# Diagonal tiles of each half as one piece with one mask of 512 columns, in an attention kernel

## The edit

`PIECES` is put together anew: the four diagonal tiles of query half 0 are one piece, those of half 1 another, and each is masked by one instruction over four tiles. The other tiles make seven pieces of four, none of them masked. A head keeps nine pieces of 512 columns; its segments are 18 instead of 13. The numbers in `AT`, `V_AT` and `ONCE`, which set each engine's order, are all new; nothing else of the kernel differs. The diff is cut to the pieces and to the orders of scores, splits and products.

```diff
@@ -27,8 +27,10 @@
 
 
 
-PIECES = [[(0, 0, 4)], [(3, 3, 1), (1, 1, 3)], [(2, 2, 2), (0, 4, 2)],
-          [(1, 4, 4)], [(2, 4, 4)], [(3, 4, 4)], [(4, 4, 4)], [(6, 6, 2), (0, 6, 2)], [(7, 7, 1), (5, 5, 3)]]
+
+PIECES = [[(0, 0, 1), (1, 1, 1), (2, 2, 1), (3, 3, 1)], [(0, 1, 3), (2, 3, 1)], [(1, 2, 2), (5, 6, 2)],
+          [(0, 4, 4)], [(1, 4, 4)], [(2, 4, 4)], [(3, 4, 4)],
+          [(4, 4, 1), (5, 5, 1), (6, 6, 1), (7, 7, 1)], [(4, 5, 3), (6, 7, 1)]]
 TAKEN = [(k, j, t) for k, piece in enumerate(PIECES) for j, s0, w in piece for t in range(s0, s0 + w)]
 assert sorted((j, t) for _, j, t in TAKEN) == [(j, t) for j in range(8) for t in range(j, 8)]
 NPC = len(PIECES)
@@ -65,101 +67,101 @@
 AT = {
     "pe": {
-        "score": (-0.92, 0.35, 1.44, 1.94, 2.41, 3.03, 4.06, 5.74, 7.31, 9.9, 10.95, 13.5, 13.97, 13.97, 15.37,
-            15.37, 15.51, 15.51),
-        "pv": (5.67, 7.2, 7.91, 8.5, 8.74, 13.35, 13.35, 13.51, 14.34, 15.4, 15.53, 16.14, 16.14, 17.18, 18.73,
-            19.85, 20.68, 20.86),
...
+        "score": (-0.64, -0.27, 1, 2.9, 3.21, 5.11, 6.74, 7.02, 7.8, 9.81, 9.81, 13.07, 13.66, 14.22, 15.34, 15.77,
+            16.16, 17.28),
+        "pv": (5.22, 7.36, 7.36, 8.66, 9.55, 11.02, 13.05, 13.76, 15.25, 15.66, 17.33, 17.33, 18.23, 18.46, 18.46,
+            19.9, 23.07, 23.07),
...
     "act": {
-        "score": (0.37, 1.56, 1.75, 3.3, 3.57, 5.48, 5.91, 7.91, 9.91, 11.01, 11.66, 12.69, 13.39, 14.19, 14.98,
-            15.14, 16.79, 17.85),
-        "split": (1.67, 3.15, 3.43, 4.83, 5.82, 7.67, 7.96, 10.17, 12, 13.28, 13.28, 13.48, 13.56, 14.97, 15.41,
-            17.86, 18.06, 18.68),
...
+        "score": (-0.51, -0.16, 0.55, 2.07, 3.72, 4.33, 6.3, 6.48, 7.32, 9.86, 11.22, 11.22, 13.09, 15.04, 15.75,
+            16.21, 16.77, 17.25),
+        "split": (0.57, 0.6, 3.54, 4.06, 4.51, 6.97, 6.97, 8.27, 10.74, 11.9, 11.99, 12.55, 15.31, 16.02, 16.02,
+            17.34, 17.84, 17.84),
...
     "pool": {
-        "score": (-2.27, -1.03, 0.22, 0.67, 0.9, 3.88, 3.88, 4.05, 4.22, 5.2, 5.42, 6.2, 6.31, 8.75, 11.19, 12.89,
-            13.17, 13.82),
-        "split": (0.79, 1.55, 2.31, 3.44, 3.54, 3.91, 4.2, 4.96, 5.6, 6.37, 7.11, 12.83, 12.83, 12.83, 13.16, 14.89,
-            16.23, 16.72),
...
+        "score": (-4.11, -3.95, -2.34, 0.26, 0.26, 0.62, 0.62, 2.11, 2.74, 2.74, 4.66, 8.57, 8.57, 8.61, 10.16,
+            10.23, 11.64, 12.64),
+        "split": (-0.09, -0.09, 1.02, 1.02, 1.35, 2.31, 2.34, 2.67, 4.14, 4.14, 4.47, 5.31, 10.17, 10.46, 11.56,
+            12.59, 13.53, 14.05),
...
```

More of the change, by code:

```diff
@@ L67 @@
     "pe": {
-        "score": (-0.92, 0.35, 1.44, 1.94, 2.41, 3.03, 4.06, 5.74, 7.31, 9.9, 10.95, 13.5, 13.97, 13.97, 15.37,
-            15.37, 15.51, 15.51),
-        "pv": (5.67, 7.2, 7.91, 8.5, 8.74, 13.35, 13.35, 13.51, 14.34, 15.4, 15.53, 16.14, 16.14, 17.18, 18.73,
-            19.85, 20.68, 20.86),
-        "max": (-10.74, -10.46, -9.62, -9.31, -9.15, -9.15, -7.58, -6.74, -4.58, -4.38, -4.38, -3.97, -3.66, -2.9,
-            -2.88, -1.77, -1.11, 0.76, 1.31, 1.47, 1.8, 2.36, 2.44, 2.69),
@@ L74 @@
[L74 to L78, removed]
+        "score": (-0.64, -0.27, 1, 2.9, 3.21, 5.11, 6.74, 7.02, 7.8, 9.81, 9.81, 13.07, 13.66, 14.22, 15.34, 15.77,
+            16.16, 17.28),
+        "pv": (5.22, 7.36, 7.36, 8.66, 9.55, 11.02, 13.05, 13.76, 15.25, 15.66, 17.33, 17.33, 18.23, 18.46, 18.46,
+            19.9, 23.07, 23.07),
+        "max": (-10.61, -10.48, -10.31, -9.75, -9.29, -8.41, -7.07, -5.26, -5.17, -4.37, -3.87, -3.48, -2.34, -2.34,
+            -1.86, -1.01, -0.38, 0.07, 0.24, 0.69, 1.8, 2, 2, 3.01),
@@ L79 @@
+        "maxT": (-2.31, 5.69),
+        "qk": (-19.57, -19.32, -15.84, -15.48),
+        "zT": (18.67, 27.21),
+        "proj": (31.39,),
+        "gate": (24.52,),
     },
     "act": {
-        "score": (0.37, 1.56, 1.75, 3.3, 3.57, 5.48, 5.91, 7.91, 9.91, 11.01, 11.66, 12.69, 13.39, 14.19, 14.98,
-            15.14, 16.79, 17.85),
-        "split": (1.67, 3.15, 3.43, 4.83, 5.82, 7.67, 7.96, 10.17, 12, 13.28, 13.28, 13.48, 13.56, 14.97, 15.41,
-            17.86, 18.06, 18.68),
-        "qk": (-20.3, -19.55, -15.98, -15.98),
@@ L86 @@
-        "zT_copy": (18.85, 26.23),
-        "g_tanh": (28.74,),
+        "score": (-0.51, -0.16, 0.55, 2.07, 3.72, 4.33, 6.3, 6.48, 7.32, 9.86, 11.22, 11.22, 13.09, 15.04, 15.75,
+            16.21, 16.77, 17.25),
+        "split": (0.57, 0.6, 3.54, 4.06, 4.51, 6.97, 6.97, 8.27, 10.74, 11.9, 11.99, 12.55, 15.31, 16.02, 16.02,
+            17.34, 17.84, 17.84),
+        "qk": (-19.33, -18.94, -16.95, -16.06),
+        "zT_copy": (18.28, 27.74),
+        "g_tanh": (27.94,),
     },
     "dve": {
-        "max": (-10.6, -10.1, -9.96, -9.41, -9.36, -8.95, -8.44, -5.38, -4.78, -4.63, -4.57, -3.51, -3.08, -2.2,
-            -2.19, -0.05, 0.43, 0.58, 1.35, 1.46, 2.78, 3.24, 3.33, 3.54),
@@ L92 @@
[L92 to L96, removed]
+        "max": (-10.58, -10.51, -9.4, -8.91, -8.39, -8.3, -6.43, -6.35, -5.95, -5.4, -4.72, -4.58, -4.45, -3.98,
+            -2.73, -2.26, -1.52, -1.44, 0.03, 0.05, 1.67, 2, 2.36, 3.85),
+        "qk_lo": (-20.5, -19.89, -14.66, -14.1),
+        "z": (12.42, 15.45, 16.3, 23.27),
+        "neg_max": (-3.57, 5.37),
@@ L97 @@
+        "g_y": (23.41,),
+        "out": (30.57,),
     },
     "pool": {
-        "score": (-2.27, -1.03, 0.22, 0.67, 0.9, 3.88, 3.88, 4.05, 4.22, 5.2, 5.42, 6.2, 6.31, 8.75, 11.19, 12.89,
-            13.17, 13.82),
-        "split": (0.79, 1.55, 2.31, 3.44, 3.54, 3.91, 4.2, 4.96, 5.6, 6.37, 7.11, 12.83, 12.83, 12.83, 13.16, 14.89,
-            16.23, 16.72),
-        "g_silu": (23.02,),
-        "out": (38.15,),
+        "score": (-4.11, -3.95, -2.34, 0.26, 0.26, 0.62, 0.62, 2.11, 2.74, 2.74, 4.66, 8.57, 8.57, 8.61, 10.16,
+            10.23, 11.64, 12.64),
@@ L105 @@
+        "split": (-0.09, -0.09, 1.02, 1.02, 1.35, 2.31, 2.34, 2.67, 4.14, 4.14, 4.47, 5.31, 10.17, 10.46, 11.56,
+            12.59, 13.53, 14.05),
+        "g_silu": (21.02,),
+        "out": (36.21,),
     },
     "sp": {
[L107 to L110, removed]
+        "qk": (-45.85, -32.41, -31.14, -30.34),
+        "neg_max": (-14.83, -4.61),
+        "out": (31.04,),
+        "lo": (-35.06, -31.5, -24.76, -23.76),
@@ L115 @@
     "pe": {
-        "v": (3.96, 4.79),
+        "v": (5.99, 6.38),
     },
     "act": {
-        "v1": (5.61, 6.88),
+        "v1": (4.97, 5.08),
     },
     "dve": {
-        "v2": (5.82, 7.75),
+        "v2": (5.67, 6.57),
     },
@@ L126 @@
 ONCE = {
[14 rows of a table removed]
-        (370.46, "xT", 0, 7), (-93.4, "w_scale", 0, 0), (-33.34, "w_scale", 1, 0), (-3.84, "w_scale", 2, 0),
-        (24.93, "w_scale", 3, 0), (31.42, "w_scale", 4, 0), (50.88, "w_scale", 5, 0),
-        (75.21, "w_scale", 6, 0), (93.56, "w_scale", 7, 0)],
[10 rows of a table removed]
[L154 to L162, removed]
[14 rows of a table added]
+        (-104.36, "w_scale", 0, 0), (-42.26, "w_scale", 1, 0), (3.39, "w_scale", 2, 0),
+        (25.61, "w_scale", 3, 0), (31.41, "w_scale", 4, 0), (37.68, "w_scale", 5, 0),
+        (78.68, "w_scale", 6, 0), (91.1, "w_scale", 7, 0)],
[10 rows of a table added]
+        (-52.54, "w_max", 1, 0), (-20.75, "w_max", 2, 0), (19.99, "w_max", 3, 0), (27.75, "w_max", 4, 0),
+        (32.82, "w_max", 5, 0), (57.26, "w_max", 6, 0), (82.37, "w_max", 7, 0)],
+    "pool": [(50.2, "norm", 0, 1), (191.62, "norm", 0, 2), (343.52, "norm", 0, 3), (-120.93, "stats0", 0, 0),
+        (-88.34, "stats0", 0, 1), (44.88, "stats", 0, 1), (167.02, "stats", 0, 2), (335.39, "stats", 0, 3),
+        (-68.46, "w_scale", 0, 0), (-6.46, "w_scale", 1, 0), (-3.74, "w_scale", 2, 0),
+        (14.27, "w_scale", 3, 0), (27.72, "w_scale", 4, 0), (34.22, "w_scale", 5, 0),
+        (69.71, "w_scale", 6, 0), (89.47, "w_scale", 7, 0)],
+    "sp": [(-45.6, "w", 0, 0), (-0.29, "w", 1, 0), (9.76, "w", 2, 0), (19.93, "w", 3, 0), (39.92, "w", 4, 0),
+        (65.62, "w", 5, 0), (91.34, "w", 6, 0), (160.5, "w", 7, 0), (-21.8, "neg_max0", 0, 0)],
 }
```

## What the kernel has to compute

```python
xn = _layernorm(x)
q = einsum('bse,hde->bhsd', xn, Wq) + bq        # k and v alike
scores = einsum('bhsd,bhtd->bhst', q, k) / 8
scores = where(triu(ones, 1), -inf, scores)      # causal
att = softmax(scores) / 8
s = einsum('bhst,bhtd->bhsd', att, v).reshape(b, s, h * dh) @ proj
g = silu(xn @ quantize_int4(kernel) + bias + (xn @ a) @ b)
out = x + s * g
```

## The kernel as it stood

| | before |
|---|---|
| median of 3 runs | 935.09 us (931.32 to 939.35) |
| the profiled execution's own time | 932.67 us |
| its span in the profile | 930.9 us |
| mean granted clock of PE | 0.987 |
| PE busy | 873.6 us, 94% |
| POOL busy | 830.8 us, 89% |
| ACT busy | 802.3 us, 86% |
| DVE busy | 802.1 us, 86% |

### Profiler output for the unedited kernel

How to read it: one execution, slowest core, us unless ns; L and a number is a source line. 1 busy time by engine, 2 the same in 40 slices (tenths; PEclk the granted TensorE clock), 3 DMA queues, 4 the chain that set the end, 5 groups by cost and what they waited for, 6 DMA issues and landing times. The chain is left out here.

```text
span 930.9 us, 30679 instructions
## 1 busy us (share of the span) xinstructions
PE 873.6 (94%) x10914; PEld 640.0 (69%) x10914; DVE 802.1 (86%) x2585; ACT 802.3 (86%) x1587; POOL 830.8 (89%) x1077
## 2 busy tenths in 40 slices
PE   3799989999999998999999999899999999999986
PEld 2456666777777776777777776677777777777665
DVE  7799998999888986989988998788998889888862
ACT  2388988999989888999999997899999999998984
POOL 2078999999989999999999999999999999999995
PEclk9899999999999999999999999899999999999998
DMA  4333221333322223222223432123332223223300
GB/s 114 68 81 76 61 53 45 73 73 67 67 60 61 70 65 71 63 56 64 48 65 74 95 69 63 31 58 73 74 73 61 65 55 72 47 66 74 72 6 7
DMA packets 50936, 59.04 MB, mean 63 GB/s; under 512 B 13648, under 2 KB 26208, under 8 KB 50784
## 3 DMA queue, kind: packets, MB, share of 16 engines
q1 hardware_dynamic: 50784, 57.08, 27.3%
HBM read 4.36 MB, written 2.10 MB: 7 GB/s over the span
## 5 line engine op out<-in xcount | busy, mean ns | idle before, releaser
L505 POOL TENSOR_TENSOR p_lo<-probs,p_hi 128x512 f16<-128x512 f32 x576 | 658.8, 1160 | 10.8 <-ACT p_hi L572 6.2
L562 ACT ACTIVATE probs<-bank 128x512 f32<-128x512 f32 x576 | 338.6, 600 | 52.3 <-PE bank L905 36.4
L572 ACT ACTIVATE p_hi<-probs 128x512 f16<-128x512 f32 x576 | 356.7, 637 | 9.6 <-POOL probs L547 7.0
L927 PEld LDWEIGHTS bank<-V,p_hi 128*128 128x128 f16 x4608 | 254.0, 98 | 65.8 <-issue 8.1
L927 PE MATMUL bank<-V,p_hi 128*128 128x65 f16 (+1 forms) x4608 | 274.6, 194 | 4.3 <-POOL p_lo L505 2.5
L691 DVE CUSTOM_DVE_ANT_0 bank<-bank,causal 128x128 f32<-128x128 f32 (+3 forms) x512 | 251.2, 497 | 28.0 <-PE bank L950 20.0
L927 PE MATMUL bank<-V,p_lo 128*128 128x65 f16 x2304 | 259.7, 194 | 0.0
L904 PE MATMUL bank<-QA,KA 128*128 128x512 f16 (+3 forms) x832 | 241.4, 315 | 14.5 <-ACT probs L562 11.0
L905 PE MATMUL bank<-QB,KB 67*128 67x512 f16 (+3 forms) x832 | 253.1, 315 | 0.0
L950 PE MATMUL bank<-KA,QA 128*128 128x512 f16 (+3 forms) x768 | 227.8, 330 | 10.5 <-DMA QA<-QH 3.9
L927 PEld LDWEIGHTS bank<-V,p_lo 128*128 128x128 f16 x2304 | 213.0, 98 | 0.0
(11 more groups left out here) (120 smaller groups left out, 985.7 us busy)
## 6 DMA issues: line engine op xcount, KB each, us to landing
QA<-QH SPq DMA_DIRECT2D x128, 128.0 KB, 2.3
KA<-KH SPq DMA_DIRECT2D x64, 128.0 KB, 2.4
KB<-KH SPq DMA_DIRECT2D x64, 128.0 KB, 2.4
KA<-KL SPq DMA_DIRECT2D x64, 128.0 KB, 2.4
QB<-QL SPq DMA_DIRECT2D x64, 128.0 KB, 2.3
out_dram<-out_sb SPq DMA_DIRECT2D x32, 64.0 KB, 2.0
QB<-neg_max SPq DMA_DIRECT2D x126, 2.0 KB
x_sb<-in_L_attn_x_dram SPq DMA_DIRECT2D x3, 512.0 KB, 4.3
```

What stands on the lines that cost most here:

```text
L505: inc(pool.tensor_tensor(out=p_lo[:, (u * 2 * NPC + n) % PART_SLOTS, 0:cols], in0=probs[:, (u * 2 * NPC + n) % SLOTS, 0:cols], in1=p_hi[:, ...
L562: inc(nc.scalar.activation(probs[:, (u * 2 * NPC + n) % SLOTS, 0:cols], score_ps[n % 2][:, 0:cols], ACT.Exp, scale=1.0 / SCALE), probs_ready)
L572: inc(nc.scalar.activation(p_hi[:, (u * 2 * NPC + n) % PART_SLOTS, 0:cols], probs[:, (u * 2 * NPC + n) % SLOTS, 0:cols], ACT.Copy), p_hi_r ...
L927: last = mm(dst if v.shape[-1] == D + 1 else dst[:, 0:D], p, v, start=t // 4 in fresh, stop=x == len(products) - 1 and j == LAST_KEYS[t], ...
```

## Forecast, written ahead of the run

The prediction took PE to bound the kernel, with POOL close behind. From 935 us it took off 14 us of PE's holes and added 2 us for more matmuls: 923 us, between 906 and 942 us.

## Measured

The kernel now needs 3.0% more time.

The changed kernel takes 964.52 us (median of 3 runs, 959.61 to 965.3) against 935.09 us before: a ratio of 1.0305, 95% interval 1.0272 to 1.0338. It is slower by about 3%, some 29 us. The profiled execution has a span of 962.8 us and a mean granted clock of 0.978 for PE (930.9 us and 0.987 before).

The account below looks back on a forecast made before the run.

Parts of the forecast that it names:

- the scenario for the other side: Each unit: new step order and longer mask open ACT-POOL waits, PE idle about 0.5 us; 950 us; chance of slower 0.15.
- POOL's work: Masks on POOL: one of 512 columns takes about 663 ns, saving 0.68 us a head, 44 us over 64 heads.
- PE's holes: PE's idle time, some 23 us between 45 and 850 us: a bit over half, 14 us, comes back.
- The additional matmuls: On PE, ten more matmuls a head: cost goes by columns, which are unchanged, so 2 us in all.
- That PE bounds: Steady stretch, 650 to 750 us: PE busy all 100 us, POOL 95.1; PE bounds at 26.5 us a unit.

## Review

### Why the prediction was wrong

I had forecast 923 us, between 906 and 942 us; the kernel took 964.52 us.

- **The main cause.** The change moved the numbers that set each engine's order along with the pieces, and those orders lose the time. The new pieces with the orders of before took 935.9 us, 1.0006 times the kernel before (0.9987 to 1.0024). With the new per-unit orders of PE, ACT and DVE put in, and the steps that come once and the orders of POOL and SP left as before, it was 963.23 us, a ratio of 1.0298, as much as the whole change. The loss is 27 us between these two kernels, which differ in nothing else. It is not one of clock: in the second kernel's runs PE was granted 0.982 to 0.985 on average, in those of the kernel before, on the same chip, 0.982 to 0.987.
- **The step that failed worst.** The sum had two terms, 14 us given back and 2 us for more matmuls, and none for the new orders of steps. They stood only in the scenario for the other side, as waits of 0.5 us a unit that end at 950 us. The size was nearly double, 29 us instead of 15. Between the two profiled executions, whose spans differ by 32 us, 11 us are gone when POOL makes the output add of the third of the 32 units (one batch and one pair of heads each), 0.2 us go in each undisturbed unit, one in which PE never stands (26.45 against 26.2 us), and the rest in single units. In the changed kernel PE waited 11.4 us for the transfers of the row maxima and 10.9 us for POOL's splits, against 3.0 and 2.5 us before, and 5.8 us for exps, against 11.0 us. So the waits seen on PE make up only part of the loss.
- **The way to the other side, half right.** It put the new orders and the longer mask with ACT's copy behind it together, as waits between ACT and POOL. Such waits did open: POOL stood 82.0 us for ACT's `p_hi` ahead of its splits (10.8 us before), and ACT 31.3 us for POOL's splits ahead of its exps (13.7 us before, both between 120 and 920 us). But ACT's copy waited no longer for the mask, 5.3 us against 7.0 us. With every mask of the changed kernel cut to 16 columns it took 958.41 us, 6 us less than 964.52 us, and a like cut in the kernel before saved 3 us too.
- **POOL's work, right.** I extrapolated 663 ns for a mask of 512 columns and 44 us saved in all. It was 669 ns, and the masks' busy time fell by 42.0 us.
- **PE's holes, wrong.** I expected POOL's relief to give back 14 us, a bit over half of the 23 us in which PE is idle between 45 and 850 us. It gives back next to nothing: 36 us less of POOL's work with the new pieces and the old orders changed the time by 0.06%, the cost of the additional matmuls included, and 49.7 us less in the kernel before, by narrow masks, made it 0.3% faster (0.1 to 0.5%), some 3 us. A release by POOL in front of an idle PE was rare: PE waited 2.5 us for splits before. Most of the holes were waits that a faster POOL does not shorten.
- **The additional matmuls, about right.** I put them at 2 us. With the first two pieces of the kernel before cut into single tiles, the same 640 pairs of a matmul and a weight load more, it took 938.18 us, a ratio of 1.003 (1.0007 to 1.0053), about 3 us. Matmuls of 128 columns start 0.06 us apart, a quarter of the 0.22 us of 512. The Trainium skill's page TensorE: Matmul & The Clock Gate (Back-to-back issue gap) gives two figures for 128 columns, 134 cycles for a matmul by itself and about 81 ns in a stream of weight loads and matmuls. This trace agrees with the first (0.06 us; 134 cycles at 2.4 GHz are an estimated 56 ns by that page) and not with the second, though every matmul here loads weights.
- **That PE bounds, right for the undisturbed stretches.** From 650 to 750 us PE was busy for all 100 us before, and the unit of 26.2 us stayed when POOL lost 36 or 50 us of work. My 26.5 us was 1% too long. Some 66 of the 10,914 matmuls come once, and I divided them among the 32 units as well; that makes about half of it, and the rest is that the 100 us counted are no whole number of units.

What stays open: which of the three engines' new orders is at fault, and whether the new orders would lose as much with the old pieces, which was not run. With ACT's order put back as well, so that only PE and DVE had new ones, the kernel took 981.85 us, worse than either full set, as ACT then waited 46.9 us for PE's transposes of `z`, against 0.9 us with its new order. Nor is it shown that the once-only steps are harmless by themselves. The changed kernel's third output add came at 181.60 us, and at 178.95 us with those steps and the orders of POOL and SP put back; the whole times differ by 1.3 us, less than the runs scatter.

### What to carry to other kernels

Where every engine runs a fixed list and the busiest is full, the lists are part of the cost: a change that brings new lists is two changes, and each has to be timed without the other before either is credited or blamed. Relief for the engine in second place should be priced by the time that the first one demonstrably waits for it (2.5 us here, and 0 to 3 us came back), not by what it saves in work (36 to 50 us). An operation that comes once a unit is a better ruler than busy shares: the distances between its starts show where the time goes and how long an undisturbed unit is. The orders of two engines can only be judged together: the same work took 935.9, 963.2 and 981.9 us with three sets of them.

### What the runs showed of the hardware

A mask on POOL has a large fixed part: 204 ns for 16 columns, 294 ns for 128, 417 ns for 256 and 669 ns for 512, so one of 512 columns costs little more than half of four of 128.

On PE the granted clock went to the lower of its two levels (0.50, 1.2 GHz) once in about the first 50 us of both kernels, behind a gap in PE's work. In windows of 5 us, with the columns used above, the kernel before had PE busy for 1.09 us and then the lower clock:

```profile
30.00:35.00 5.00, 1.09 (x6) 0.42 (x5) 3.74 (x8) 1.66 (x3) 0.00 (x0) 0.83 0.86 192
35.00:40.00 5.00, 4.64 (x13) 2.58 (x14) 3.51 (x13) 0.60 (x1) 0.00 (x0) 0.50 0.00 0
```

In the changed kernel the gap came later, 2.55 us busy of 5 us, and the lower clock held for 10 us:

```profile
35.00:40.00 5.00, 2.55 (x12) 1.00 (x12) 3.60 (x13) 0.79 (x2) 0.00 (x0) 0.99 0.50 112
40.00:45.00 5.00, 4.44 (x11) 1.64 (x11) 4.25 (x13) 0.60 (x1) 0.00 (x0) 0.50 0.00 0
45.00:50.00 5.00, 4.45 (x14) 2.57 (x14) 3.60 (x13) 1.28 (x2) 0.00 (x0) 0.50 0.02 4
```

It is not what makes the start late. The kernel with new orders for PE, ACT and DVE alone had less of the lower clock at the start than the kernel before, and its third output add was still 8.3 us behind that of the new pieces with the old orders.

```profile
35.00:40.00 5.00, 4.58 (x15) 2.24 (x15) 4.16 (x16) 1.20 (x2) 0.00 (x0) 0.66 0.00 0
```
